# Attention and expert kernel on one core: the next batch's queries one step ahead in a second buffer, its row turns too, and the memory turns woven with the weighted sum

## The chip, the cores and the metric

The kernel runs on one core of a Trainium2 chip. The metric is the device time of one execution in microseconds (us). A profiled execution gives one trace, with the start and length of each instruction on TensorE (PE), its weight loads (PEld), VectorE (DVE), ScalarE (ACT), GpSimd (POOL) and SyncE (SP).

## The reference

16 batches, 512 query rows each, 256 features, 1601 memory rows in each batch. Cut to what matters:

```python
xn = layernorm(x)
q = xn @ Wq.T + bq;  k = mem @ Wk.T + bk;  v = mem @ Wv.T + bv
scores = einsum('btd,bsd->bts', q, k) / sqrt(256)
attn = softmax(scores where they are in the top 32 of their row, else -inf)
x = x + (attn @ v) @ Wo.T + bo
# then, with layernorm(x): a shared gated network, and 16 experts
# of which each row uses its 2 best by softmax(x @ Wr)
x = x + shared(x) + sum over the 2 best of gate * expert(x)
```

All is float32. The output is x, 16 x 512 x 256.

## The kernel before, in words

There are three stages: attention with the routing of the rows (to about 1,100 us), the expert tiles, and at the end the shared network with the gathering of expert rows. The change lies in the attention stage alone.

**The attention stage** walks over 64 tiles t of 128 query rows, four to a batch: b = t // 4, and j = t % 4 is the place in the batch. Every engine runs its own `step(t, b, j, par)` in one order written out by hand, and semaphores hold the engines together. `walk` unrolls tiles 0 to 15, runs tiles 16 to 55 in a loop of eight tiles (two batches) for each round, and unrolls the rest. So the loop jumps back four times, each time between a step with j = 3 and one with j = 0 (t = 24, 32, 40, 48).

The projections of queries and keys are folded into one matrix (`Aqk`), and those of values and output into another (`Cvo`). A batch needs: its rows normalised (`xn`), turned so that features lie on partitions (`xnT`), multiplied to queries (`qT`), and its memory rows turned (`memT`).

In step t the engines do this:

- **TensorE** multiplies the scores of tile t into four PSUM banks (L1361); turns the masked probabilities of tile t-2 in four groups of 4, 4, 4 and 1 chunks (`turn_prob`, L1372); applies `Cvo` to the finished tile t-3 (outP, L1419 by way of the helper's L1273); and makes the weighted sum of tile t-2 in two halves of 13 chunks each (`weigh`, L1378), the first half between the turns, the second behind them. Work that is due once a batch is put `beside` these or behind them. All turns go through two PSUM buffers `turnP`, and `give` waits until ScalarE has read the buffer used two turns before (`s_turnread`).
- **ScalarE** copies the scores to SBUF in two pieces (L841, L844), adding the row constant; copies each turned group out of `turnP` (`copy_probT`, L872, and others); takes the exponential of the scores of tile t-1 (`exp_score`, L889), then `exp_rest`: the exponentials of its best 32 and of the scores without the 32 best (L880, L883); copies the finished sum (attT, L921); and does the two layer norms' work: `sums1` (L788, L792), `squares1` (L799), `normed1` (L770), `normed2` (L778).
- **VectorE** finds the top 32 of tile t by four rounds of MAX8 and MATCH_REPLACE8 over 1601 scores (L1102, L1116, L1122, L1127), the last replacement one step later (L1081); adds the finished tile to the residual (L1034), and routes rows.
- **GpSimd** subtracts the exponentials of the rest from those of all scores, in two pieces, which leaves the top 32 (`prob`, L633, `s_masked`), and has the reciprocal roots of the norms, the row constants (L589 to L604) and the scatter of rows (L624).

Before the change, batch b+1 is prepared in the steps of batch b: `squares1` in j = 0, the reciprocal root and `normed1` in j = 1, the turns of the rows in j = 2, and in j = 3 the queries and memory turns: query 0, two memory turns, query 1, six memory turns (`MEM_BEHIND`), each turn followed by two chunks of `weigh` while there are any. `qT` is one buffer, so the queries can be made only after the last scores of the batch. ScalarE's `exp_rest` in j = 3 lies between the first two memory copies and the copy of query 1. `sums1` for batch b+2 lies in j = 3.

Of the kernel before, what the change touches and what calls it, by code (L numbers as in the profile page):

```python
# [5 lines left out]
P = 128  # L6
# [5 lines left out]
ACT = mybir.ActivationFunctionType  # L12
# [6 lines left out]
TPB = 4  # L19
# [20 lines left out]
def since(v, first):  # L40

    return not isinstance(v, int) or v >= first


def live(v, lag, n):

    return not isinstance(v, int) or 0 <= v - lag < n


def xattn_moe_kernel(nc, x, ctx_1024, Wq, bq, Wk, bk, Wv, bv, Wo, bo, Wr, Wg, Wu, Wd, Sg, Su, Sd, out):  # L50
# [40 lines left out]

    MEM_TURNS = DC * NG

    MEM_BEHIND = (0, 1), (2, 3, 4, 5, 6, 7)
    assert NG == 4 and DC == 2 and TPB == 2 * DC

    def rows(c):
# [5 lines left out]
    with ExitStack() as ctx:  # L103
# [113 lines left out]
        def reuse(of, n):  # L217
# [28 lines left out]
        etanh, ehid = (xnT[:, 0, 0:2 * P].rearrange("p (q n) -> p q n", q=2),  # L246
                       xnT[:, 0, 2 * P:4 * P].rearrange("p (q n) -> p q n", q=2))
        staged = xn[:].rearrange("p (q c) f -> p q (c f)", q=2).rearrange("p q (c f) -> p q c f", c=DC)
        flat_probT = probT[:].rearrange("p c n -> p (c n)")
        at[0] = 0  # L250
        iota_t = reuse(flat_probT, TC)
# [281 lines left out]
        def _(pool):  # L533
# [94 lines left out]
            def step(t, b, j, par):  # L628
# [5 lines left out]
                if isinstance(b, int) and b == B + 1 and j == 0:  # L634

                    pool.wait_ge(s_pv, NT)
                    nc.gpsimd.iota(iota_t, pattern=[[P, TC]], base=0, channel_multiplier=1,
                                   allow_small_or_imprecise_dtypes=True).then_inc(s_iota, 1)
                if j == 0 and live(b, 3, B):
                    integers(b - 3, (par + 1) % 2)  # L640
                if j < 2 and live(b, 3, B):
# [2 lines left out]
                if j == 1 and live(b, 2, B):  # L644
# [3 lines left out]
                                            ALU.subtract).then_inc(s_shift, 1)  # L648
                    nc.gpsimd.tensor_tensor(rexp[:, :, E:E + 2], rtop[:, :, 0:2], rtop[:, :, 0:1].to_broadcast([P, TPB, 2]),
                                            ALU.subtract).then_inc(s_shift, 1)  # L650
                if j == 1 and live(b, -1, B):
                    if since(b, 1):
                        rstd_of_squares(b + 1)
                    else:
                        rstd_of(meanvar, rstd, neg_mean_rstd, s_ln, 4 * TPB, s_lnp, LNK)
                if j == 2 and live(b, -1, B):
                    add_bias(b + 1)
                if j == 2 and live(b, 2, B):
# [73 lines left out]
        def _(act):  # L732
# [21 lines left out]
                if c == DC - 1:  # L754
                    signal(s_xnT)

            def copy_qT(c):
                src = take()
                nc.scalar.activation(qT[:, c, :], src[:], ACT.Identity, scale=SCALE,
                                     bias=a_bias[:, c:c + 1]).then_inc(s_turnread, 1)  # L760


# [61 lines left out]
            for i in range(DC):  # L824
                copy_memT(0, i)
            for c in range(DC):
                copy_qT(c)
            for i in range(DC, MEM_TURNS):
                copy_memT(0, i)

            def step(t, b, j, par):
# [19 lines left out]
                def beside(i):  # L851

                    if j == 0 and i <= DC and live(b, 2, B):
                        src = take()
                        if i == 0 and since(b, 3):
                            act.wait_ge(s_keep, b * 16 - 32)
                        if i < DC:
                            nc.scalar.activation(xn2T[:, i, :], src[:], ACT.Copy).then_inc(s_turnread, 1)
                        if i == 2:
                            nc.scalar.activation(logit[:], src[:, 0:TPB * E].rearrange("p (j e) -> p j e", e=E),  # L860
                                                 ACT.Copy).then_inc(s_turnread, 1)
                            signal(s_logit)
                    if j == 2 and i in (1, 2) and live(b, -1, B):
                        copy_xnT(i - 1)
                def copy_probT(g):
                    if live(t, 2, NT):
# [23 lines left out]

                for g in GROUPS[:2]:
                    copy_probT(g)
                if j == 3 and live(b, -2, B):
                    sums1(b + 2, (0, 1))
                if j == 0 and live(b, -1, B) and since(b, 1):
                    squares1(b + 1, (0, 1))
                for i in range(NG - 1):
                    if i + 2 < NG:
                        copy_probT(GROUPS[i + 2])
                    beside(i)  # L900
                exp_score()
                if j != 3:
                    exp_rest()
                if j == 1 and live(b, 2, B):
                    act.wait_ge(s_shift, b * 2 - 2)
                    nc.scalar.activation(rexp[:], rexp[:], ACT.Exp).then_inc(s_rexp, 1)
                beside(NG - 1)
                if j == 3:
                    for i in range(DC):
                        if live(b, -1, B):  # L910
                            copy_qT(i)
                            for m in MEM_BEHIND[i]:
                                copy_memT((par + 1) % 2, m)
                        if i == 0:
                            exp_rest()
                if live(t, 2, NT):
                    act.wait_ge(s_pv, t - 1)
                    if since(t, 3):

                        act.wait_ge(s_proj, t - 2)  # L920
                    nc.scalar.activation(attT[:], pvP[:, 0:D].rearrange("p (c n) -> p c n", c=DC), ACT.Copy).then_inc(s_att, 1)  # L921
                if j == 3 and live(b, -2, B):
                    sums1(b + 2, (2, 3))
                if j == 0 and live(b, -1, B) and since(b, 1):
                    squares1(b + 1, (2, 3))
                if j == 2 and live(b, 2, B):
                    src = take()
                    nc.scalar.activation(rank[:], src[:, 0:TPB * E].rearrange("p (j e) -> p j e", e=E),
                                         ACT.Copy).then_inc(s_turnread, 1)
                    signal(s_rankc)  # L930
                if j == 1 and live(b, -1, B):
                    normed1(b + 1)
                if j == 3 and live(b, 1, B):
                    normed2(b - 1, (par + 1) % 2)
# [334 lines left out]
        def _(pe):  # L1269
            pe.wait_ge(s_const, 11)  # L1270
            def product(to, terms):
                for n, (lhsT, rhs) in enumerate(terms):
                    mm = pe.matmul(to, lhsT, rhs, start=(n == 0), stop=(n == len(terms) - 1))  # L1273
                return mm
# [77 lines left out]
            def step(t, b, j, par):  # L1352
                if live(t, 0, NT):

                    if since(t, 1):
                        pe.wait_ge(s_score, t * 2)
                    for n, (a, z) in enumerate(CHUNKS):
                        if j == 0:

                            pe.wait_ge(s_turnread, turn.now(DC * (NG - 1 - n)))  # L1360
                        mm = product(scoreP[:, 512 * n:512 * n + z - a], [(qT[:, k, j * P:(j + 1) * P], memT[:, par, k, a:z]) for k in range(DC)])  # L1361
                        if z in (HALF, SP):
                            mm.then_inc(s_scored, 1)
                if t == 0:
# [22 lines left out]
                def beside(i):  # L1387


                    if j == 0 and live(b, 2, B):  # L1390
# [5 lines left out]
                        if i == 2:  # L1396
# [6 lines left out]
                                mm = product(to[:, n * E:(n + 1) * E],  # L1403
                                             [(xn2T[:, k, n * P:(n + 1) * P], Wr_sb[:, k, :]) for k in range(DC)])
                            mm.then_inc(s_turn, 1)
                    if j == 2 and i in (1, 2) and live(b, -1, B):
                        if i == 1:
                            pe.wait_ge(s_xn, b * TPB + 2 * TPB)
                        turn_rows(xn_part, i - 1)
# [14 lines left out]
                for i, g in enumerate(GROUPS):  # L1424
# [7 lines left out]
                            copied.append(turn_prob(GROUPS[i + 2]))  # L1432
                    beside(i)
                done = 0
                if j == 3 and live(b, -1, B):
                    for i in range(DC):
                        query(i)
                        for m in MEM_BEHIND[i]:
                            turn_mem(b + 1, (par + 1) % 2, m)
                            if done < SC - 2:  # L1440
                                weigh(1, range(done, done + 2), mq)
                                done += 2
                if live(t, 2, NT):
                    weigh(1, range(done, SC), mq).then_inc(s_pv, 1)
                if j == 2 and live(b, 2, B):
# [138 lines left out]
```

## Time and profile before

| what | value |
|---|---|
| median of 3 runs | 1546.0 us (1543.54 to 1546.55) |
| the profiled execution's own time | 1544.4 us |
| its span, first to last instruction | 1542.7 us |
| mean granted TensorE clock | 0.977 |
| busy share of the span: PE, DVE, ACT, POOL | 95%, 80%, 57%, 53% |

The span is 1.7 us shorter than the execution's own time. A busy share is a mean over three stages with different limits. The length of a matmul in the trace includes its tail, which overlaps the next one, so the pace of TensorE is read from starts and not from lengths. All times in the rows are from the span's start.

### The profile page before, as it was taken

To read this page: it belongs to the slowest core of one execution; us is meant where nothing else is said; L and a number is where in the kernel's file an instruction comes from. 1 tells how busy PE (TensorE), PEld (TensorE's weight loads), DVE (VectorE), ACT (ScalarE), POOL (GpSimd) and SP (SyncE) were. 2 spreads that over 40 slices of the span, in tenths; PEclk is the share of its full clock that TensorE was granted. 3 is DMA by queue.
4 is the path that set the end of the run, shared out by engine and by line. 5 is a ranking of instruction groups with operands and counts; after the bars stand their busy time and mean duration, and the time that the engine had idled before them with its cause. 6 is when DMAs were issued, how large, how long until landed. Compare 5 with 4: busy or idle time off the path is not lost.

```text
span 1542.7 us, 31241 instructions
## 1 busy us (share of the span) xinstructions
PE 1460.1 (95%) x8853; PEld 1167.0 (76%) x8853; DVE 1229.9 (80%) x1927; ACT 876.9 (57%) x1815; POOL 820.1 (53%) x1189
## 2 busy tenths in 40 slices
PE   7799999999999999999999999998559999999997
PEld 4577877777787877878878777777559999965564
DVE  2999999999999999999999999999143333347777
ACT  3566676677767677666766766654226565531110
POOL 3325255656555565555655556553654444457776
PEclk9999999999999999999999999998779999999999
DMA  6001202113021120311113021120566555536665
GB/s 188 1 2 43 71 15 84 54 45 98 10 91 45 55 72 27 98 40 60 56 43 99 15 85 38 47 92 12 184 189 181 172 168 168 168 125 203 204 198 167
DMA packets 116224, 143.18 MB, mean 93 GB/s; under 512 B 10807, under 2 KB 103790, under 8 KB 116078
## 3 DMA queue, kind: packets, MB, share of 16 engines
q1 hardware_dynamic: 81838, 87.86, 18.6%
q0 software_dynamic: 12352, 33.59, 6.8%
q10 hardware_dynamic: 21888, 19.93, 3.8%
q8 instruction: 74, 1.21, 0.3%
q14 instruction: 72, 0.59, 0.1%
HBM read 86.81 MB, written 54.53 MB: 92 GB/s over the span
## 4 chain that ended last, share of the span: by engine, by line
PE 50%; issue 24%; DVE 14%; POOL 8%; ACT 2%; DMA 1%; DVEq 1%; POOLq 0%; SPq 0%; ACTq 0%
PE scoreP L1273 19%; PE pvP L1378 11%; POOL work L726 7%; PE turnP L1273 5%; PE outP L1273 4%; DVE work L1116 4%; PE turnP L1323 3%; DVE work L1127 3%; DVE best L1122 2%; PE turnP L1372 2%; PE pvP L1273 2%; PE turnP L1508 2%; DVE work L1081 2%; PE turnP L1330 1%; POOL expert_in L624 1%
## 5 line engine op out<-in xcount | busy, mean ns | idle before, releaser
L1378 PE MATMUL pvP<-probT,mem 128*128 128x128 f32 (+1 forms) x3328 | 427.2, 276 | 0.0
L1378 PEld LDWEIGHTS pvP<-probT,mem 128*128 128x128 f32 (+1 forms) x3328 | 404.5, 193 | 5.0 <-issue 1.4
L1122 DVE MAX8 best<-work 128x8 f32<-128x1601 f32 x192 | 350.1, 1823 | 14.2 <-DVE work L1116 5.3
L1273 PE MATMUL scoreP<-memT,qT 128*128 128x512 f32 (+1 forms) x1024 | 356.0, 500 | 0.8 <-ACT work L844 0.8
L633 POOL TENSOR_TENSOR work<-work 128x1024 f32<-128x1024 f32 (+1 forms) x128 | 220.4, 1744 | 227.5 <-ACT work L883 225.9
L1273 PEld LDWEIGHTS scoreP<-memT,qT 128*128 128x128 f32 x1024 | 188.6, 189 | 145.7 <-issue 123.4
L1127 DVE MATCH_REPLACE8 work<-best,work 128x1601 f32<-128x1601 f32 x128 | 231.8, 1811 | 0.8 <-issue 0.8
L872 ACT ACTIVATE probT<-turnP 128x512 f32<-128x512 f32 (+1 forms) x256 | 125.0, 515 | 108.8 <-PE turnP L1372 108.8
L1273 PEld LDWEIGHTS scoreP<-qT,xn 128*128 128x128 f32 x1152 | 151.8, 193 | 9.6 <-ACT qT L951 1.8
L1203 DVE SCALAR_TENSOR_TENSOR xnT<-xnT,scoreP 128x128 f32<-128x128 f32 x144 | 41.4, 288 | 143.7 <-ACT xnT L947 142.4
L1273 PE MATMUL scoreP<-qT,xn 128*128 128x128 f32 x1152 | 153.4, 276 | 0.4
L624 POOL DMA_INDIRECT expert_in<-xn,slot_i x128 | 129.1, 1009 | 45.4 <-issue 32.0
L726 POOL DMA_INDIRECT work<-expert_out,gidx x128 | 126.5, 988 | 47.9 <-issue 47.9
L1102 DVE MAX8 best<-work 128x8 f32<-128x1601 f32 x64 | 116.0, 1812 | 36.9 <-ACT work L844 36.4
L1372 PE MATMUL turnP<-ident,work 128*128 128x128 f32 (+1 forms) x832 | 125.5, 278 | 14.4 <-issue 7.6
L841 ACT ACTIVATE work<-scoreP,rowc 128x1024 f32<-128x1024 f32 x64 | 71.4, 1115 | 98.7 <-PE scoreP L1273 92.7
L705 POOL COPY xn<-work 128x256 f32 x144 | 57.9, 402 | 123.2 <-issue 91.2
L1372 PEld LDWEIGHTS turnP<-ident,work 128*128 128x128 f32 (+1 forms) x832 | 101.2, 144 | 25.0 <-issue 8.1
L1081 DVE MATCH_REPLACE8 work<-best,work 128x1601 f32<-128x1601 f32 x64 | 115.9, 1811 | 0.0
L1116 DVE MATCH_REPLACE8 work<-best,work 128x1601 f32<-128x1601 f32 x64 | 115.9, 1811 | 0.0
L1273 PE MATMUL scoreP<-memT,Sgu_sb 128*128 128x512 f32 x256 | 112.5, 592 | 0.0
L883 ACT ACTIVATE work<-work,negmax 128x1601 f32<-128x1601 f32 x64 | 103.6, 1618 | 10.7 <-DVE work L1081 10.7
(173 smaller groups left out, 2164.1 us busy)
## 6 DMA issues: line engine op xcount, KB each, us to landing
mem<-in_ctx_dram SPq DMA_DIRECT2D x16, 1536.0 KB
mem<-expert_in SPq DMA_DIRECT2D x144, 128.0 KB, 2.1
expert_out<-work ACTq DMA_DIRECT2D x144, 128.0 KB, 1.8
res<-in_x_dram SPq DMA_DIRECT2D x16, 512.0 KB, 4.1
kept<-xn2T SPq DMA_DIRECT2D x16, 512.0 KB, 3.0
memT<-kept SPq DMA_DIRECT2D x16, 512.0 KB, 3.9
out_dram<-res SPq DMA_DIRECT2D x15, 512.0 KB, 3.3
expert_in<-xn,slot_i POOLq DMA_INDIRECT x128, 2.4
```

What stands on the lines that cost most here:

```text
L624: nc.gpsimd.indirect_dma_start(out=expert_in[:, :], out_offset=bass.IndirectOffsetOnAxis(ap=slot_i[:, q, n, k:k + 1], axis=0), in_=xn2[:, ...
L633: nc.gpsimd.tensor_tensor(prob[:, a:z], prob[:, a:z], rest[:, j % 2, a:z], ALU.subtract).then_inc(s_masked, 1)
L726: nc.gpsimd.indirect_dma_start(out=gath[:, h * TPB + r, k, :], out_offset=None, in_=expert_out[:, :], in_offset=bass.IndirectOffsetOnAxis( ...
L872: nc.scalar.activation(probT[0:r, g[0]:g[-1] + 1, :], src[0:r, 0:len(g) * P].rearrange("p (c n) -> p c n", n=P), ACT.Copy).then_inc(s_turn ...
L1081: nc.vector.match_replace(rest[:, q, :], best[:, q, 8 * ROUNDS - 8:8 * ROUNDS], rest[:, q, :], GONE).then_inc(s_last, 1)
L1102: nc.vector.max(best[:, q, 0:8], score[:, q, :]).then_inc(s_topk, 1)
L1116: nc.vector.match_replace(rest[:, q, :], best[:, q, 0:8], score[:, q, :], GONE).then_inc(s_topk, 1)
L1122: nc.vector.max(b8, rest[:, q, :]).then_inc(s_topk, 1)
L1127: nc.vector.match_replace(rest[:, q, :], b8, rest[:, q, :], GONE).then_inc(s_topk, 1)
L1273: mm = pe.matmul(to, lhsT, rhs, start=(n == 0), stop=(n == len(terms) - 1))
L1372: mm = pe.transpose(to[0:rows(c), n * P:(n + 1) * P], prob[:, c * P:c * P + rows(c)], ident[:])
L1378: mm = pe.matmul(pvP[:, h * P:(h + 1) * P], mem[0:rows(c), mq, c, h * P:(h + 1) * P], probT[0:rows(c), c, :], start=(c == 0), stop=(c == S ...
```

## The change

- `qT` gets a second buffer: the SBUF tile `hid`, which the attention stage doesn't use otherwise. Batch b uses buffer par = b % 2.
- The next batch's row turns move from j = 2 to j = 1, its two queries from j = 3 to j = 2, where six chunks of `weigh` lie between them and seven behind.
- What comes before them moves one step too: `sums1` for b+2 to j = 2, `squares1` for b+2 to j = 3, the reciprocal root on GpSimd and `normed1` to j = 0.
- In j = 3 TensorE makes the eight memory turns in one row, with 2, 2, 2, 2, 2, 1, 1 and 0 chunks of `weigh` behind them. ScalarE copies all eight, and `exp_rest` of this step comes only after them.

```diff
-    MEM_BEHIND = (0, 1), (2, 3, 4, 5, 6, 7)
+    WOVEN = (2, 2, 2, 2, 2, 1, 1, 0)
+        qTs = [qT, hid]
GpSimd:
+                if j == 0 and live(b, -1, B):
+                    (rstd_of_squares(b + 1), or rstd_of for batch 1; ahead of integers and scatter)
-                if j == 1 and live(b, -1, B):
-                    (the same)
ScalarE:
-                nc.scalar.activation(qT[:, c, :], src[:], ACT.Identity, scale=SCALE,
+                nc.scalar.activation(qTs[q][:, c, :], src[:], ACT.Identity, scale=SCALE,
-                    if j == 2 and i in (1, 2) and live(b, -1, B):
+                    if j == 1 and i in (1, 2) and live(b, -1, B):
                         copy_xnT(i - 1)
-                if j == 3 and live(b, -2, B):
-                    sums1(b + 2, (0, 1))
-                if j == 0 and live(b, -1, B) and since(b, 1):
-                    squares1(b + 1, (0, 1))
+                if j == 2 and live(b, -2, B):
+                    sums1(b + 2, (0, 1))
+                if j == 3 and live(b, -2, B):
+                    squares1(b + 2, (0, 1))
...
                 exp_score()
+                if j == 2 and live(b, -1, B):
+                    copy_qT(0, (par + 1) % 2)
                 if j != 3:
                     exp_rest()
+                if j == 2 and live(b, -1, B):
+                    copy_qT(1, (par + 1) % 2)
...
                 if j == 3:
-                    for i in range(DC):
-                        if live(b, -1, B):
-                            copy_qT(i)
-                            for m in MEM_BEHIND[i]:
-                                copy_memT((par + 1) % 2, m)
-                        if i == 0:
-                            exp_rest()
+                    if live(b, -1, B):
+                        for m in range(MEM_TURNS):
+                            copy_memT((par + 1) % 2, m)
+                    exp_rest()
(then attT; the second halves of sums1 in j == 2 and of squares1 in j == 3;
 normed1(b + 1) in j == 0 instead of j == 1; normed2 in j == 3 as before)
TensorE:
-(qT[:, k, j * P:(j + 1) * P], memT[:, par, k, a:z])
+(qTs[par][:, k, j * P:(j + 1) * P], memT[:, par, k, a:z])
-                    if j == 2 and i in (1, 2) and live(b, -1, B):
+                    if j == 1 and i in (1, 2) and live(b, -1, B):
                         (turn_rows of xn)
+                if j == 2 and live(b, -1, B):
+                    query(0)
+                    if live(t, 2, NT):
+                        weigh(1, range(SC // 2), mq)
+                        done = SC // 2
+                    query(1)
                 if j == 3 and live(b, -1, B):
-                    for i in range(DC):
-                        query(i)
-                        for m in MEM_BEHIND[i]:
-                            turn_mem(b + 1, (par + 1) % 2, m)
-                            if done < SC - 2:
-                                weigh(1, range(done, done + 2), mq)
-                                done += 2
+                    for m in range(MEM_TURNS):
+                        turn_mem(b + 1, (par + 1) % 2, m)
+                        if WOVEN[m]:
+                            weigh(1, range(done, done + WOVEN[m]), mq)
+                            done += WOVEN[m]
```

## Rows read from the trace of the kernel before

**Rows 1.** Busy time by engine in the window of one batch, granted clock, DMA.

```profile
561.00:627.00 66.00, 65.64 (x415) 52.63 (x415) 63.37 (x87) 46.00 (x87) 36.30 (x47) 1.00 0.19 60
```

**Rows 2.** Timeline of TensorE, steps t = 33 to 37: start, length, instruction, idle before.

```profile
561.14 5.55 PE L1273 MATMUL scoreP<-memT,qT 128*128 128x512 f32 x16
...
600.36 1.88 PE L1273 MATMUL turnP<-xnT,Aqk 128*128 128x512 f32 x4
602.08 0.60 PE L1323 MATMUL turnP<-ident,mem 128*128 128x128 f32 x4
...
608.58 0.60 PE L1323 MATMUL turnP<-ident,mem 128*128 128x128 f32 x4
...
609.46 0.22 PE L1323 MATMUL turnP<-ident,mem 65*128 65x65 f32 x1
609.87 0.28 PE L1323 MATMUL turnP<-ident,mem 65*128 65x65 f32 x1 [0.18 <-ACT memT L749]
...
610.26 5.55 PE L1273 MATMUL scoreP<-memT,qT 128*128 128x512 f32 x16
...
626.45 5.55 PE L1273 MATMUL scoreP<-memT,qT 128*128 128x512 f32 x16
```

**Rows 3.** TensorE's waits from 300 to 1,000 us: us in total, times, longest.

```profile
PE outP L1273 <- DVE res L1034: 3.5, 9, 0.5
```

**Rows 4.** Timeline of ScalarE, from t = 35 to t = 37.

```profile
604.21 0.31 ACT L880 ACTIVATE best_exp<-best,negmax 128x32 f32<-128x32 f32 x1
...
606.03 0.67 ACT L759 ACTIVATE qT<-turnP,a_bias 128x512 f32<-128x512 f32 x1
...
610.18 0.23 ACT L749 ACTIVATE memT<-turnP 128x65 f32<-128x65 f32 x1 [0.23 <-PE turnP L1323]
610.46 0.38 ACT L921 ACTIVATE attT<-pvP 128x256 f32<-128x256 f32 x1
610.74 0.41 ACT L788 ACTIVATE passed_by<-res 128x256 f32 x1
...
611.95 2.08 ACT L778 ACTIVATE xn<-res,neg_mean_rstd,rstd 128x256 f32 x4
614.05 1.11 ACT L841 ACTIVATE work<-scoreP,rowc 128x1024 f32<-128x1024 f32 x1
615.84 0.74 ACT L844 ACTIVATE work<-scoreP,rowc 128x578 f32<-128x578 f32 x1 [0.67 <-PE scoreP L1273]
...
627.46 0.49 ACT L799 ACTIVATE passed_by<-res,minus_mean 128x256 f32 x1
```

**Rows 5.** Timeline of ScalarE where the loop jumps back (t = 31 to t = 32).

```profile
546.45 2.07 ACT L778 ACTIVATE xn<-res,neg_mean_rstd,rstd 128x256 f32 x4
549.62 1.11 ACT L841 ACTIVATE work<-scoreP,rowc 128x1024 f32<-128x1024 f32 x1 [1.10 <-issue]
550.63 0.73 ACT L844 ACTIVATE work<-scoreP,rowc 128x578 f32<-128x578 f32 x1
```

**Rows 6.** Timeline of TensorE, the scores of t = 32.

```profile
544.76 5.55 PE L1273 MATMUL scoreP<-memT,qT 128*128 128x512 f32 x16
```

**Rows 7.** Timeline of VectorE, first MAX8 of t = 8 and of t = 36.

```profile
158.32 1.83 DVE L1102 MAX8 best<-work 128x8 f32<-128x1601 f32 x1 [1.32 <-ACT work L844]
...
617.12 1.83 DVE L1102 MAX8 best<-work 128x8 f32<-128x1601 f32 x1 [1.50 <-ACT work L844]
```

**Rows 8.** Timeline of GpSimd, the masking in step t = 36.

```profile
609.82 3.74 POOL L633 TENSOR_TENSOR work<-work 128x1024 f32<-128x1024 f32 x2
```

**Rows 9.** Timeline of TensorE: outP of t = 6, scores of t = 7, 8 and 60.

```profile
121.47 1.10 PE L1273 MATMUL outP<-Cvo,attT 128*128 128x256 f32 x4 [0.83 <-DVE res L1034]
...
129.63 5.55 PE L1273 MATMUL scoreP<-memT,qT 128*128 128x512 f32 x16
...
151.82 5.55 PE L1273 MATMUL scoreP<-memT,qT 128*128 128x512 f32 x16
...
1003.78 1.45 PE L1273 MATMUL scoreP<-memT,qT 128*128 128x512 f32 x3
```

More of the change, by code:

```diff
@@ L638, in step @@
                                    allow_small_or_imprecise_dtypes=True).then_inc(s_iota, 1)
+                if j == 0 and live(b, -1, B):
+                    if since(b, 1):
+                        rstd_of_squares(b + 1)
+                    else:
+                        rstd_of(meanvar, rstd, neg_mean_rstd, s_ln, 4 * TPB, s_lnp, LNK)
                 if j == 0 and live(b, 3, B):
@@ L650, in step @@
                                             ALU.subtract).then_inc(s_shift, 1)
-                if j == 1 and live(b, -1, B):
[L652 to L655, printed above, removed]
                 if j == 2 and live(b, -1, B):
@@ L755, in copy_xnT, with copy_qT @@
                     signal(s_xnT)
-            def copy_qT(c):
+            def copy_qT(c, q):
                 src = take()
-                nc.scalar.activation(qT[:, c, :], src[:], ACT.Identity, scale=SCALE,
+                nc.scalar.activation(qTs[q][:, c, :], src[:], ACT.Identity, scale=SCALE,
                                      bias=a_bias[:, c:c + 1]).then_inc(s_turnread, 1)
@@ L826, in _ @@
             for c in range(DC):
-                copy_qT(c)
+                copy_qT(c, 0)
             for i in range(DC, MEM_TURNS):
@@ L921, in step @@
                     nc.scalar.activation(attT[:], pvP[:, 0:D].rearrange("p (c n) -> p c n", c=DC), ACT.Copy).then_inc(s_att, 1)
+                if j == 2 and live(b, -2, B):
+                    sums1(b + 2, (2, 3))
                 if j == 3 and live(b, -2, B):
-                    sums1(b + 2, (2, 3))
-                if j == 0 and live(b, -1, B) and since(b, 1):
-                    squares1(b + 1, (2, 3))
+                    squares1(b + 2, (2, 3))
                 if j == 2 and live(b, 2, B):
@@ L930, in step @@
                     signal(s_rankc)
-                if j == 1 and live(b, -1, B):
+                if j == 0 and live(b, -1, B):
                     normed1(b + 1)
@@ L1360, in step @@
                             pe.wait_ge(s_turnread, turn.now(DC * (NG - 1 - n)))
-                        mm = product(scoreP[:, 512 * n:512 * n + z - a], [(qT[:, k, j * P:(j + 1) * P], memT[:, par, k, a:z]) for k in range(DC)])
+                        mm = product(scoreP[:, 512 * n:512 * n + z - a], [(qTs[par][:, k, j * P:(j + 1) * P], memT[:, par, k, a:z]) for k in range(DC)])
                         if z in (HALF, SP):
```

## The prediction

> **What bounds the kernel now.** I read the page first, then the busy time by window, TensorE's waits, and the timelines of each engine over one batch. In the window of one batch TensorE is busy 65.64 of 66.00 us at the full clock (granted 1.00, so 2.4 GHz), VectorE 63.37, ScalarE 46.00, GpSimd 36.30 [rows 1]. So TensorE sets the pace and VectorE is close behind. From one batch's first scores to the next's I take starts at the same place: 561.14 to 626.45 is 65.31 us [rows 2]; over the 13 batches from t = 8 to t = 60 the mean is (1003.78 - 151.82) / 13 = 65.54 us [rows 9].
>
> The timelines then show where TensorE's small gaps lie. (a) outP waits for VectorE's residual, 3.5 us in nine batches of the ten up to 1,000 us, or 0.35 us a batch [rows 3]. It comes about because the step with j = 3 is long on TensorE and the others short, while VectorE's four steps are about equal. VectorE falls back in the short steps, and in the long one gets ahead of TensorE and must wait, 1.50 us before its first MAX8 of the next batch [rows 7]. (b) Beside the queries: from 602.08 to 610.26 are 8.18 us. In it are one query (1.72, from 600.36 to 602.08), six times a memory turn with two chunks (0.88, from 608.58 to 609.46), two turns of 65 rows (0.11 each) and the last chunk with its tail (about 0.28), 7.5 us. Of the other 0.7, 0.3 stands before the last turn, which waits for ScalarE's copy, and 0.38 beside the queries [rows 2]. (c) Where the loop jumps back ScalarE starts its score copy 1.10 us late with nothing to wait for [rows 5], and the step becomes 16.38 us (544.76 to 561.14) instead of 16.19 (610.26 to 626.45), 0.19 us longer [rows 2, 6].
>
> VectorE's own work is 65.31 - 1.50 = 63.8 us a batch [rows 2, 7]. TensorE's without the gaps (a), (b beside the queries) and (c) is 65.54 - 0.35 - 0.38 - 4/13 x 0.19 = 64.75 us. So nothing can win more than 0.8 us a batch, 10 us in all, and VectorE would not stop that.
>
> **TensorE's part.** No product, turn or copy is added or removed. The batch's steps only become more equal: j = 3 gives away two queries (3.44 us), j = 2 gets them and gives the row turns to j = 1. VectorE then no longer falls back behind outP, which takes gap (a), 0.35. The memory turns stand alone, which takes the 0.38 beside the queries. The gap before the last turn stays: the old and the new order both put about 1.0 us between the turn two places before it and itself, and the copy of that one needs 1.3. The new query in j = 2 waits for nothing: its buffers were turned groups 2 and 3, copied long before, and ScalarE copies query 0 before it turns to `exp_rest`. Result 64.75 us.
>
> **ScalarE's part, where the price is.** Before, `exp_rest` of j = 3 lies inside the stretch of queries, where ScalarE has time: it costs 1.82 us (604.21 to 606.03) and ends 4.2 us before the next batch's scores at 610.26 [rows 2, 4]. After, it stands behind the last memory copy, on a chain in which ScalarE has no slack at all: the last copy starts at 610.18; attT at 610.46 (0.28 to the next); `sums1` to 611.95; `normed2` to 614.05 (2.10), and there the score copy of the new batch starts without a pause, 3.79 us after its scores began [rows 4]. What the new chain takes, from the start of TensorE's batch: last copy ends at about +0.13; `exp_rest` 1.82; attT 0.28; two squares of 0.50 each (0.49 in the row, with the read of the sum behind it) in place of the two sums with the mean, so 0.99 instead of 1.21; `normed2` 2.08. Sum: +5.30. The copy's first piece takes 1.01 (549.62 to 550.63), so L844 starts at +6.31 where it started at 615.84 - 610.26 = +5.58 [rows 2, 4, 5]. That is 0.73 us late.
>
> Queued behind L844 on ScalarE are the copies of turned probabilities, and TensorE's first `weigh` waits for the first of them. How much of a delay TensorE feels, the loop's back edge shows: there L844 starts at 550.63 - 544.76 = +5.87, 0.29 late, and the step is 0.19 longer. So the first 0.10 us is free and the rest is paid in full [rows 5, 6]. For 0.73 late that is 0.63 us in each of the 13 batches. On the four back edges the 1.10 us after `normed2` comes on top, as `normed2` is still the last work ahead of the jump: L844 at +7.4, and 1.73 us. I take the 1.10 in full, since in the row it follows the end of `normed2` at 548.52; below it could be nothing, if the jump's work ran under the longer chain.
>
> For this place the Trainium skill has two rules. Advanced Engine Details and Errata, Control Flow Timing, puts an unconditional branch at about 51 ns; the row shows 1.10 us, and the measurement decides. Runtime: NRT & Kernel Launch, Instruction fetch mechanics, says that a taken branch to a place outside the present window must wait for a fetch, which agrees with the row. By the first alone the back edges would each cost about 1.05 us less, 4.2 us in all.
>
> **The loop's batches together.** Nine of 64.75 + 0.63 = 65.38 and four of 64.75 + 1.73 = 66.48 make 854.3 us, against 851.96 before: +2.4 us. By another count of the same timeline (the batch of rows 2, 65.31 less its own outP wait of 0.31 and 0.30 beside the queries, 64.6 to 64.7) it is +0.7. I take +1.5.
>
> **The start.** Up to t = 8 VectorE, which starts late, sets the pace: outP waits for it (0.83 at 121.47), and it has its first idle time only at t = 8, 1.32 us [rows 7, 9]. There the change wins: after outP of t = 6 at 121.47 TensorE needs 8.16 us to the scores of t = 7 now, and 8.16 - 0.87 (two row turns, each half a turn-and-chunks pair) + 3.44 = 10.73 after; then a step with j = 3 of 16.7 us in place of 22.19. The scores of t = 8 begin at 121.47 + 10.73 + 16.7 = 148.9 instead of 151.82: 2.9 us earlier, and VectorE can follow to within its 1.3 us of idle and the lag it had. I take -3.0. At the end nothing moves: batch 15 has no next one.
>
> **What else moves, at no cost.** GpSimd's mask waits for `exp_rest`: now it starts at 609.82, held up by the row constants; after, at +2.0, and its first piece (about 2.1 of the 3.74) is done at +4.1, where TensorE turns at +5.4, so 1.3 us stay [rows 2, 8]. The reciprocal root (4 small operations, some 1.9 us) goes ahead of integers and scatter, in time in which GpSimd waits for VectorE's slots; GpSimd is busy 36 of 66 us [rows 1]. `normed1` in j = 0 (2.1 us) replaces four squares (2.0) there. The loads of x and memory keep their places in SyncE's queue; the sums for b+2 need x one step sooner, still some 8 us behind its issue. Without these covers each would cost at most its own length, 2 us a batch.
>
> Sum: +1.5 - 3.0 = -1.5 us. The profiled execution was 1544.4 (span 1542.7), 1.6 below the median, so it goes to 1542.9, and the median of 1546.0 to **1544.5 us**.
>
> **The rivals.** *A, as worked out:* -1.5, own range -5 to +2, as 0.15 us on the chain's end is worth 2 us over 13 batches. Chance 0.5. *B, the moved exponential is hidden or cheap:* if the 1.10 at the back edge runs under the chain, the sum is -1.5 - 4 x 1.1 = -6; if TensorE feels no delay at all, another 13 x 0.63 less, -14. For it: the copies of probabilities have some slack; against: L844 at +5.87 already costs. This is also the place of the skill's 51 ns branch. Chance 0.24. *C, slower:* the hand-overs in ScalarE's chain (copy to `exp_rest` to attT to squares to `normed2`) each take a little more than back to back, and all of it is paid on TensorE. From 0.12 us a batch it is no gain, from 0.36 it is slower by over 0.2%; at 0.5 it is +5 (1551). For it: small pauses of 0.1 to 0.3 stand between dependent operations in the same stretch (the copy at 610.18 ends at 610.41, attT starts at 610.46; the last turn waits 0.18); against: normed2 to L841 is back to back [rows 2, 4]. Chance 0.16. *D, the start gives nothing:* VectorE's late start sets t = 8 all the same, +1.5. Chance 0.1.
>
> **How the numbers follow.** A measurement of this kernel tells a change of about 0.2%, 3.1 us, from none. Faster by more than that: B 0.23 and the lower part of A 0.12, 0.35. Slower: C 0.13, A and D 0.03 together, 0.16. Within: 0.49. The range takes A and D whole, the back-edge case of B and most of C: 1538 to 1549.5; A's own is 1541 to 1546.5.
>
> **What would show it.** Right: outP's waits for the residual gone from 300 to 1,000 us; VectorE's idle time before the first MAX8 of a batch about 1 us, and not zero; ScalarE's L841 with j = 0 at +5.3 after TensorE's first score, +6.4 on four of them; the step with j = 0 at 16.8 and 17.9 us, j = 3 at 16.7, j = 2 at 17.3; TensorE waiting in j = 0 for ScalarE's probT copies, which appears nowhere now. Wrong: L841 still at +3.8, or TensorE's steps with j = 0 at 16.2 us (B); j = 0 above 17.2 without a back edge (C); outP waits in other steps, or memory turns that wait for their copies one by one.

## The result and the profile after

| what | before | after |
|---|---|---|
| median of 4 runs each | 1544.77 us (1543.32 to 1546.55) | 1534.18 us (1534.1 to 1534.3) |
| ratio, 95% interval | | 0.9941 (0.9929 to 0.9954) |
| the profiled execution | 1544.4 us | 1534.12 us |
| its span | 1542.7 us | 1532.4 us |

The change makes the kernel 0.6% faster, 10.6 us, where 1.5 us were predicted. The time lies below the range (1538 to 1549.5).

The busy time of one batch in the changed kernel (columns as in [rows 1]):

```profile
605.00:671.00 66.00, 65.72 (x415) 52.82 (x415) 64.38 (x87) 45.89 (x90) 37.37 (x52) 1.00 0.18 58
```

TensorE still sets the pace at the full clock; VectorE has gone from 63.37 to 64.38 of 66 us and has hardly any idle time left.

Timeline of TensorE in the changed kernel, the batch that answers to [rows 2], from t = 35 to t = 37 (the lines of the code have moved by 3 to 4; the scores now read `hid` in every second batch):

```profile
599.15 0.60 PE L1327 MATMUL turnP<-ident,mem 128*128 128x128 f32 x4
...
603.57 0.60 PE L1327 MATMUL turnP<-ident,mem 128*128 128x128 f32 x4
...
604.23 0.22 PE L1327 MATMUL turnP<-ident,mem 65*128 65x65 f32 x1
...
604.86 0.28 PE L1327 MATMUL turnP<-ident,mem 65*128 65x65 f32 x1
...
605.25 5.55 PE L1277 MATMUL scoreP<-memT,hid 128*128 128x512 f32 x16
...
612.69 1.13 PE L1382 MATMUL pvP<-probT,mem 128*128 128x128 f32 x8 [0.15 <-ACT probT L875]
...
621.83 1.45 PE L1277 MATMUL scoreP<-memT,hid 128*128 128x512 f32 x3
```

The step with j = 0 takes 621.83 - 605.25 = 16.58 us, 0.39 more than in [rows 2], and in it stands the wait that was foretold: the first chunks of the weighted sum wait for ScalarE's copy of the probabilities. The row gives 0.15 us of idle time; counted in starts, these chunks come 612.69 - 605.25 = 7.44 us after the scores, where they come after 7.12 in the kernel before, and their own record is 0.07 longer (1.13 instead of 1.06). Together that is the 0.39. The steps with j = 1, 2 and 3 take 14.35, 17.30 and 16.72 us. The sum is 64.95 us a batch in the mean, and no batch from t = 8 on is more than 0.05 off it; before it was 65.54 in the mean.

Timeline of ScalarE in the same place, which answers to [rows 4]:

```profile
605.17 0.23 ACT L752 ACTIVATE memT<-turnP 128x65 f32<-128x65 f32 x1 [0.25 <-PE turnP L1327]
605.29 0.31 ACT L883 ACTIVATE best_exp<-best,negmax 128x32 f32<-128x32 f32 x1
...
607.12 0.37 ACT L925 ACTIVATE attT<-pvP 128x256 f32<-128x256 f32 x1
607.38 0.50 ACT L802 ACTIVATE passed_by<-res,minus_mean 128x256 f32 x1
...
608.37 2.07 ACT L781 ACTIVATE xn<-res,neg_mean_rstd,rstd 128x256 f32 x4
610.33 1.11 ACT L844 ACTIVATE work<-scoreP,rowc 128x1024 f32<-128x1024 f32 x1
611.33 0.73 ACT L847 ACTIVATE work<-scoreP,rowc 128x578 f32<-128x578 f32 x1
```

From the last memory copy to the new batch's first score copy nothing stands idle. That copy starts 610.33 - 605.25 = 5.08 us after TensorE's first score (3.79 in [rows 4]; 5.30 predicted).

The same chain where the loop jumps back, t = 31 to t = 32, which answers to [rows 5], and under it TensorE there ([rows 6]):

```profile
543.42 2.07 ACT L781 ACTIVATE xn<-res,neg_mean_rstd,rstd 128x256 f32 x4
545.38 1.11 ACT L844 ACTIVATE work<-scoreP,rowc 128x1024 f32<-128x1024 f32 x1
```

```profile
540.30 5.55 PE L1277 MATMUL scoreP<-memT,qT 128*128 128x512 f32 x16
...
547.74 1.13 PE L1382 MATMUL pvP<-probT,mem 128*128 128x128 f32 x8 [0.15 <-ACT probT L875]
```

This is where the prediction fails. The 1.10 us of issue are gone. The copy starts at 545.38 - 540.30 = +5.08 as in every other batch, not at +6.4, and the step takes 16.58 us too.

TensorE's and VectorE's waits from 300 to 1,000 us in the changed kernel (TensorE's answer to [rows 3]), and below them VectorE's longest in the kernel before, from 300 to 960 us:

```profile
PE pvP L1382 <- ACT probT L875: 1.1, 7, 0.2
```

```profile
DVE best L1106 <- issue: 7.6, 6, 1.9
DVE best L1106 <- ACT work L847: 1.8, 2, 1.4
```

```profile
DVE best L1102 <- ACT work L844: 16.0, 10, 2.0
```

outP no longer waits for a residual. VectorE waited 16.0 us for ScalarE's score copies in the stretch from 300 to 960 us before; now it is 1.8 in the longer one. What it has left is 7.6 us in which nothing is waited for, mostly at the loop's back edges.

### The profile page after: what moved, and what is told of

It reads as the page before. It is cut to its first block, busy times and chain, and to the rows that moved or that the text cites. A ratio compares the mean times of both kernels' runs of the same rounds, so it can differ in the third digit from the quotient of the medians.

```text
span 1532.4 us, 31241 instructions
## 1 busy us (share of the span) xinstructions
PE 1459.7 (95%) x8853; PEld 1172.1 (76%) x8853; DVE 1229.7 (80%) x1927; ACT 873.4 (57%) x1815; POOL 819.0 (53%) x1189
## 4 chain that ended last, share of the span: by engine, by line
PE 54%; issue 18%; POOL 17%; DVE 6%; ACT 3%; POOLq 1%; DMA 1%; SPq 0%; DVEq 0%; ACTq 0%
PE scoreP L1277 22%; PE pvP L1382 14%; POOL work L729 6%; PE outP L1277 4%; PE turnP L1277 4%; PE turnP L1376 3%; POOL expert_in L627 3%; POOL work L636 2%; PE pvP L1277 2%; PE turnP L1516 2%; POOL xn L597 2%; DVE best L1126 1%; DVE work L1131 1%; PE turnP L1327 1%; POOL xn L592 1%
## 5 line engine op out<-in xcount | busy, mean ns | idle before, releaser
L1382 PE MATMUL pvP<-probT,mem 128*128 128x128 f32 (+1 forms) x3328 | 435.1, 277 | 2.0 <-ACT probT L875 1.4
L1382 PEld LDWEIGHTS pvP<-probT,mem 128*128 128x128 f32 (+1 forms) x3328 | 410.7, 193 | 24.4 <-issue 21.1
L1277 PE MATMUL scoreP<-memT,qT 128*128 128x289 f32 (+1 forms) x512 | 178.1, 500 | 0.5 <-ACT work L847 0.5
L1277 PE MATMUL scoreP<-memT,hid 128*128 128x289 f32 (+1 forms) x512 | 177.9, 500 | 0.0
L1277 PEld LDWEIGHTS scoreP<-memT,qT 128*128 128x128 f32 x512 | 94.4, 189 | 73.0 <-issue 61.8
L1277 PEld LDWEIGHTS scoreP<-memT,hid 128*128 128x128 f32 x512 | 94.4, 189 | 71.9 <-issue 61.5
L844 ACT ACTIVATE work<-scoreP,rowc 128x1024 f32<-128x1024 f32 x64 | 71.1, 1111 | 86.0 <-PE scoreP L1277 73.3
```

The lines of the kernel that those rows point to most:

```text
L1382: mm = pe.matmul(pvP[:, h * P:(h + 1) * P], mem[0:rows(c), mq, c, h * P:(h + 1) * P], probT[0:rows(c), c, :], start=(c == 0), stop=(c == S ...
```

## The experiments

Each was timed beside the kernel before on the same chip, in two rounds, in which that took 1543.40 us (self wait, exponential inside, squares 3 and 1, other weave) and 1543.33 us (the others). Steps are read as the distance from TensorE's first score of a tile to that of the next; "+" is the distance from TensorE's first score of the batch. The last column is the time from TensorE's first scores of t = 0 to those of t = 60, in each profile: it leaves out the prologue, which differs by up to 2.5 us among these profiles, and it stands for one execution of each kernel.

| kernel | median us | ratio to before (95%) | copy at, ordinary / back edge | j = 0, ordinary / back edge | j = 3 | batch, mean | t = 0 to 60 |
|---|---|---|---|---|---|---|---|
| before | 1543.4 | 1 | +3.8 / +4.9 | 16.19 / 16.38 to 16.43 | 20.75 to 21.28 | 65.54 | 977.8 |
| changed | 1534.2 | 0.9941 (0.9929 to 0.9954) | +5.1 / +5.1 | 16.58 / 16.58 | 16.72 | 64.95 | 967.3 |
| self wait | 1543.2 | 0.9998 (0.9987 to 1.0008) | +5.2 to +5.5 / +6.6 to +6.9 | 16.7 to 17.0 / 18.1 to 20.1 | 16.72 | 65.95 | 979.9 |
| exponential behind, alone | 1553.4 | 1.0061 (1.0044 to 1.0078) | +5.1 to +5.3 / +6.6 to +6.8 | 16.6 to 16.8 / 18.1 to 18.3 | 20.6 to 21.2 | 66.29 | 987.3 |
| mean later, alone | 1543.5 | 1.0004 (0.9992 to 1.0016) | +3.8 / +4.0 to +4.2 | 16.19 / 16.19 | 20.74 to 21.27 | 65.51 | 977.4 |
| exponential inside | 1541.4 | 0.9988 (0.9979 to 0.9998) | +3.8 / +3.8 to +3.9 | 16.19 / 16.19 | 17.72 | 65.56 | 975.8 |
| squares 3 and 1 | 1528.4 | 0.9901 (0.9885 to 0.9918) | +4.6 / +4.6 | 16.19 / 16.19 | 16.72 | 64.65 | 963.4 |
| other weave | 1528.6 | 0.9902 (0.9885 to 0.9918) | +5.1 / +5.1 | 16.58 / 16.58 | 16.40 | 64.71 | 963.5 |
| both | 1528.2 | 0.9901 (0.9885 to 0.9918) | +4.6 / +4.6 | 16.19 / 16.19 | 16.40 | 64.52 | 961.4 |

The changed kernel's row is from the first comparison, where the kernel before took 1544.77 us. It was not timed again beside the variants, so its median and theirs can't be subtracted directly: below, a variant is set against the changed kernel by the last column, and by how far each lies under its own kernel before (10.6 us for the changed one).

### Where the price of the back edge went

Before the change, ScalarE's end of j = 3 holds a wait for its own sums, in front of the mean (`sums1`, `act.wait_ge(s_sum, ...)`). The change moves that wait to j = 2 along with `sums1`. The first experiment puts such a wait back.

```diff
                 if j == 3 and live(b, -2, B):
                     squares1(b + 2, (2, 3))
+                    act.wait_ge(s_square, b * TPB + TPB)
```

> The changed kernel, with one wait more on ScalarE: ahead of normed2 in j = 3 it waits for its own last square to be finished. In the kernel before, such a wait (for its own sums, ahead of the mean) stood in the same place and ScalarE's first score copy came 1.1 us late at the loop's back edges; in the changed kernel it stood elsewhere and the copy came at +5.08 at back edges and elsewhere alike. Theory T1: ScalarE's sequencer reads ahead and takes the jump while queued work still runs, unless a wait for own work holds it; then the jump's work (some 3.4 us from the wait's end to the copy) shows. It expects the first score copy of the batch at about +5.2 in ordinary batches and about +6.6 at the four back edges, TensorE's step with j = 0 there about 18.0 us instead of 16.58, and the time 5 to 7 us above the changed kernel's (about 1540). Rival T2: the jump's work ends at a fixed place after TensorE's first score, about +4.9, whatever stands in ScalarE's chain; it expects +5.1 to +5.3 at back edges too and no more than 1 to 2 us in time (about 1535.5).

Timeline of ScalarE in this kernel, t = 31 to t = 32 (TensorE's first score at 541.23):

```profile
544.66 2.08 ACT L781 ACTIVATE xn<-res,neg_mean_rstd,rstd 128x256 f32 x4 [0.22 <-ACT passed_by L802]
547.85 1.11 ACT L844 ACTIVATE work<-scoreP,rowc 128x1024 f32<-128x1024 f32 x1 [1.11 <-DVE best L1127]
```

The hole after `normed2` is back, 1.11 us. The row names VectorE's last MAX8 of the tile before as releaser. It ended 0.3 us before the copy, but the copy doesn't wait for it: in the changed kernel the same MAX8 runs from 544.79, and the copy starts in the middle of it, at 545.38.

```profile
544.79 1.81 DVE L1126 MAX8 best<-work 128x8 f32<-128x1601 f32 x1
```

The copy starts 547.85 - 541.23 = +6.62 at this back edge and at +5.51 in the loop's ordinary batches. T1 is right. From t = 8 to t = 60 this kernel needs 13.0 us more than the changed one: 10.1 at the four back edges (18.31, 18.14, 20.06 and 19.95 us instead of 16.58), 2.9 in the others, where the wait itself costs 0.14 us in the unrolled part and 0.33 to 0.42 in the loop, and all of it reaches TensorE. Why it costs more inside the loop the runs don't show. That is more than T1's 5 to 7, by the ordinary batches and by two back edges of 20 us (last section). The medians put it at 10.4 us: this kernel lies 0.2 us under its own kernel before, the changed one 10.6. One wait for own work takes back the gain of the whole change.

The second takes the kernel before and does one part of the change alone.

```diff
                             for m in MEM_BEHIND[i]:
                                 copy_memT((par + 1) % 2, m)
-                        if i == 0:
-                            exp_rest()
+                    exp_rest()
```

> The kernel before, with one part of the change alone: exp_rest of j = 3 behind all memory copies. The queries stay in j = 3, and the mean with its wait for ScalarE's own sums stays ahead of normed2. The chain before the next batch's first score copy gets 1.82 us longer, as in the changed kernel: copy at +5.4 in ordinary batches, TensorE's step with j = 0 0.6 to 0.8 us longer, j = 3 shorter by 0.2 to 0.3 beside the queries. Theory T1 (a wait for own work holds the jump): at the four back edges the wait for the sums ends at about +3.3 and the copy starts at +6.6 to +6.9, the step is 18.0; in all 13 x 0.4 + 4 x 1.2 = 10 us slower than the kernel before, about 1553. Rival T2 (a longer chain hides the jump by itself): +5.4 at back edges too, 5 us slower, about 1548.

Timeline of ScalarE, t = 31 to t = 32 (TensorE's first score at 549.51):

```profile
552.57 0.21 ACT L792 ACTIVATE minus_mean<-sums 128x4 f32<-128x4 f32 x1
552.85 2.08 ACT L778 ACTIVATE xn<-res,neg_mean_rstd,rstd 128x256 f32 x4
556.31 1.11 ACT L841 ACTIVATE work<-scoreP,rowc 128x1024 f32<-128x1024 f32 x1 [1.39 <-issue]
```

The copy starts at +6.80, and at +5.33 in ordinary batches; the time is 10 us above that of the kernel before, as T1 has it. A longer chain does not hide the jump by itself. This is the kernel for which the prediction's working on ScalarE was right: with the wait in its old place the 1.1 to 1.4 us at the back edges do come on top.

The third moves the wait and nothing else, in the kernel before.

```diff
-                if ns[-1] == TPB - 1:
-                    act.wait_ge(s_sum, b * TPB - TPB)
-                    nc.scalar.activation(minus_mean[:], sums[:], ...)
+            def mean1(b):
+                (the same two lines)
...
                 if j == 0 and live(b, -1, B) and since(b, 1):
+                    mean1(b + 1)
                     squares1(b + 1, (0, 1))
```

> The kernel before, with only the mean of the sums and its wait for them moved from the end of j = 3 to the next step, ahead of the squares. Nothing else changes. T1 (a wait for own work holds the jump): at the back edges the first score copy starts at +3.8 as in other batches, not at +4.9, the 1.10 us of idle issue are gone and the step with j = 0 is 16.2 there. T2 (the jump costs what it costs): +4.9 stays. In time at most 4 x 0.2 = 0.8 us, no change that can be told.

Timeline of ScalarE, t = 31 to t = 32 (TensorE's first score at 544.35):

```profile
544.55 0.38 ACT L923 ACTIVATE attT<-pvP 128x256 f32<-128x256 f32 x1
...
545.63 2.06 ACT L778 ACTIVATE xn<-res,neg_mean_rstd,rstd 128x256 f32 x4
548.33 1.11 ACT L842 ACTIVATE work<-scoreP,rowc 128x1024 f32<-128x1024 f32 x1 [0.64 <-PE scoreP L1275]
```

The copy starts at +3.98 instead of +4.86, L845 at its old +5.58, and TensorE's step is 16.19 in place of 16.38. T1 had expected +3.8; at the four back edges it is +3.98 to +4.16, so that 0.2 to 0.4 us of the jump still show in ScalarE's copy, but TensorE doesn't feel them. The time doesn't change, as expected.

The kernels together give the mechanism a measure. Before the change the mean starts where its wait for ScalarE's own sums ends:

```profile
546.17 0.20 ACT L792 ACTIVATE minus_mean<-sums 128x4 f32<-128x4 f32 x1
```

From the end of the last wait that can have held ScalarE's sequencer to the first copy behind the jump pass 549.62 - 546.17 = 3.45 us here, and 3.45 to 3.50 at the four back edges. With the wait put back it is 3.19 (544.66 to 547.85; 3.19 to 3.46 at the four), with the exponential behind 3.74 (552.57 to 556.31; 3.49 to 3.74). With the mean moved, the last such wait is probably attT's for TensorE's finished sum, and from attT's start it is 3.78 (544.55 to 548.33; 3.78 to 3.96, and 3.60 to 3.68 in the kernel with the exponential inside). In the changed kernel that wait should be fulfilled at the same place, about +0.2; 3.8 to 4.0 us from there end at +4.0 to +4.2, while ScalarE's own work goes on to +5.08 (and to +4.59 in the kernel with squares 3 and 1, which has no hole either). The Trainium skill (Advanced Engine Details and Errata, Sequencer Loop) has the sequencer push engine instructions into a queue and execute control instructions itself, so that it can be ahead of its engine. The runs agree, as the 1.10 us are gone wherever enough queued work stands ahead of the jump, and show besides that one wait for own work in that stretch brings 1.1 to 1.4 us of idle time back. Two things stay open. How far ahead the sequencer can be was not tested, so a limit on the queued work, and not attT's wait, may start the count in the kernels without a wait for own work. And what the 3.2 to 4.0 us consist of no row shows: the fetch of the jump's target that the Trainium skill describes (Runtime: NRT & Kernel Launch, Instruction fetch mechanics) would fit and wasn't tested by itself.

### The price of the chain's end

Two edits were aimed at TensorE's 0.39 us in j = 0. The first moves one of the two squares behind attT to the front, to the others, where ScalarE stood idle for 0.38 us.

```diff
                 if j == 3 and live(b, -2, B):
-                    squares1(b + 2, (0, 1))
+                    squares1(b + 2, (0, 1, 2))
...
-                    squares1(b + 2, (2, 3))
+                    squares1(b + 2, (3,))
```

> The changed kernel, with three of the four squares of j = 3 in their first place, where ScalarE had 0.38 us idle before the copy of turned group 2, and one in the last place. The chain before the next batch's first score copy becomes 0.5 us shorter. If TensorE's wait in j = 0 (16.58 us instead of 16.19) is the price of that chain's end, as predicted, the copy starts at +4.6, L847 at +5.6, the step returns to 16.2 and the time falls by 13 x 0.39 = 5 us, to about 1529. If the 0.39 has another cause (the place of normed1, GpSimd's masks), the step stays at 16.58 and the time within 1 us of 1534.2. If the group 2 copy is late instead, the step with j = 3 grows by 0.1 to 0.3 and half of the gain is lost.

Timeline of ScalarE, t = 35 to t = 36 (TensorE's first score at 601.47):

```profile
604.09 2.07 ACT L781 ACTIVATE xn<-res,neg_mean_rstd,rstd 128x256 f32 x4
606.06 1.10 ACT L844 ACTIVATE work<-scoreP,rowc 128x1024 f32<-128x1024 f32 x1
607.06 0.74 ACT L847 ACTIVATE work<-scoreP,rowc 128x578 f32<-128x578 f32 x1
```

The copy starts at +4.59, its second piece at +5.59, and the step is 16.19 again. TensorE in the same step:

```profile
608.59 1.05 PE L1382 MATMUL pvP<-probT,mem 128*128 128x128 f32 x8
...
617.66 0.59 PE L1277 MATMUL scoreP<-memT,hid 128*128 128x512 f32 x1
```

The first chunks of the weighted sum again come at +7.12 and wait for nothing. In time 3.8 us are won over the changed kernel in the last column of the table, and 4.4 by the medians, each under its own kernel before. 13 x 0.39 would be 5.1, and 1.2 of it go to outP, which now waits for VectorE in j = 2 behind three back edges (17.64 us in t = 34). So the 0.39 was the price of the chain's end. The rule of the prediction came from two points, L844 at +5.58 for nothing and at +5.87 for 0.19, and later points lie on it: +6.08 costs 0.39 (changed), +6.23 0.53 and +6.51 0.81 (self wait), +6.33 0.63 and, at a back edge, +7.77 2.09 (exponential behind, alone). After the first 0.1 us all of the delay is paid, up to 2 us.

The other puts the exponential back where it was.

```diff
                     if live(b, -1, B):
-                        for m in range(MEM_TURNS):
+                        for m in range(2):
                             copy_memT((par + 1) % 2, m)
                     exp_rest()
+                    if live(b, -1, B):
+                        for m in range(2, MEM_TURNS):
+                            copy_memT((par + 1) % 2, m)
```

> The changed kernel, with exp_rest of j = 3 back in its old place, between the second and the third memory copy; all else as changed. Theory that the exponential must stand behind the turns, since without the queries there is no time between them: turn 4 waits for the copy of turn 2, some 1.0 us of wait for TensorE in j = 3 (17.7 instead of 16.72), while the step with j = 0 returns to 16.2 (0.39 less): +0.6 us for each of 15 batches, +8 to +9 us against the changed kernel, about 1543. Rival, that ScalarE's copies have slack enough among the turns: j = 3 stays under 17.0 and the time falls to about 1530.

Timeline of TensorE, t = 35:

```profile
604.31 0.60 PE L1330 MATMUL turnP<-ident,mem 128*128 128x128 f32 x4
604.74 0.61 PE L1385 MATMUL pvP<-probT,mem 128*128 128x128 f32 x4
606.13 0.66 PE L1330 MATMUL turnP<-ident,mem 128*128 128x128 f32 x4 [0.78 <-ACT memT L752]
```

The fifth turn waits, j = 3 takes 17.72 and j = 0 16.19: 0.61 us a batch lost, 8.6 us in the last column and by the medians too (2.0 us under its own kernel before, instead of 10.6). Once the queries are gone from the memory turns, there is no room for 1.82 us of exponential among them, and behind them is the better place though it costs 0.39.

### The turn that waits for its copy

```diff
-    WOVEN = (2, 2, 2, 2, 2, 1, 1, 0)
+    WOVEN = (2, 2, 2, 1, 1, 2, 2, 0)
```

> The changed kernel with the chunks behind the memory turns as 2, 2, 2, 1, 1, 2, 2, 0 instead of 2, 2, 2, 2, 2, 1, 1, 0. In the changed kernel 0.35 us stand before the last turn, which waits for the copy of turn 5 (about 1.0 us after that turn began, the copy needs 1.3). Now 1.4 us of work lie between them. Expected if that wait is the whole of it: j = 3 at 16.4 instead of 16.72, 15 x 0.3 = 4.5 us less, about 1530; but ScalarE's last copy then ends later relative to TensorE's next step by the same 0.3, so that the chain ahead of the first score copy ends at +5.4 instead of +5.08 and gives the 0.3 back in j = 0 (16.9): then no change, 1534. I hold the second for likelier (0.7).

Timeline of TensorE, end of t = 35:

```profile
599.26 0.22 PE L1327 MATMUL turnP<-ident,mem 65*128 65x65 f32 x1
...
599.82 0.22 PE L1327 MATMUL turnP<-ident,mem 65*128 65x65 f32 x1
```

The last turn no longer waits, and j = 3 is 16.40. What I held for likelier, that j = 0 gives it back, didn't happen: the copy stays at +5.08, since the last turn keeps its distance to the next batch's first score, and the chain starts from there. The time is 3.8 us below the changed kernel's in the last column, 4.2 by the medians, each under its own kernel before; 15 x 0.32 are 4.8, and here too outP waits in j = 2 behind the back edges take a part.

### Both together

> The changed kernel with both edits that helped alone: three squares first and one last, and the weave 2, 2, 2, 1, 1, 2, 2, 0. TensorE alone would then need 16.19 + 14.35 + 17.30 + 16.40 = 64.24 us a batch, 0.7 less than the changed kernel (64.95), 9 us in all, about 1525. But VectorE's own work is 63.9 us, and at the four back edges its first MAX8 starts 1.7 to 2.0 us late with nothing to wait for, which makes 64.4 to 64.5 a batch. I expect that VectorE then sets the pace: outP's waits for the residual come back in some batches, the period is 64.4 to 64.6, and the time 1526 to 1528, so less than the sum of the two gains (15.5 us under the kernel before for each alone would make 21).

Waits of TensorE from 300 to 960 us, and VectorE at the back edge of t = 32:

```profile
PE outP L1277 <- DVE res L1038: 2.8, 3, 1.1
```

```profile
540.39 1.81 DVE L1126 MAX8 best<-work 128x8 f32<-128x1601 f32 x1
...
542.20 0.25 DVE L1079 TENSOR_REDUCE slot<-onehot 128x128 f32 x1
544.14 1.83 DVE L1106 MAX8 best<-work 128x8 f32<-128x1601 f32 x1 [1.68 <-issue]
```

The two gains do not add: 1528.2 us, by the timing no better than either alone (in the last column of the table 2 us better), and 0.2 above the range that I had expected. TensorE's steps are as short as planned (16.19, 14.35, 17.30, 16.40, 64.24 us), but after each back edge VectorE begins its first MAX8 1.7 to 2.0 us late with nothing to wait for, and behind three of them TensorE's outP then waits 0.8 to 1.1 us for the residual in j = 2. The mean batch is 64.52. Three kernels so share the lowest time, 15 us under the kernel before; by these rows the next limit is VectorE with its own jump.

VectorE's jump has the same look as ScalarE's. Its last MAX8 ahead of the jump stands behind a wait for its own last result (`dve.wait_ge(s_topk, ...)`), and from that MAX8's start to the first MAX8 behind the jump pass 544.14 - 540.39 = 3.75 us; over the four back edges of this kernel it is 3.75 to 4.05, in the changed kernel 3.76 to 3.94. That the same mechanism is at work there is my reading, as no run moves VectorE's wait.

## Why the prediction was wrong, point by point

- **What bounds the kernel, and the parts on TensorE:** right, but for the size of the base. The waits of outP are gone, the queries in j = 2 wait for nothing, and the steps came out as worked out: 14.35, 17.30 (17.3) and 16.72 (16.7). The count of the base was too high: 64.75 us, where the steps show 64.95 - 0.39 = 64.56. The view of waits doesn't list the small ones (in t = 15 and 19 outP waits some 0.15 that stand nowhere), so (a) was worth about 0.46 us a batch and not 0.35, and the slower first product behind each wait (0.07) went with it. 13 x 0.19 = 2.5 us, of which the second count of the same timeline had taken back 0.9. The ceiling was too low with it: "nothing can win more than 0.8 us a batch, 10 us in all" counted the wait before the last turn as fixed, and with both edits a batch is 65.54 - 64.52 = 1.02 us shorter, 13.2 us from t = 8 to t = 60.
- **The chain on ScalarE:** right in its order, place and effect, and 0.22 us too long: 5.08 instead of 5.30, 6.08 instead of 6.31. I had added lengths of instructions, but they overlap the next one by about 0.1 each: `normed2` takes 1.96 from its start to the next one's (608.37 to 610.33), the exponentials 1.83 from 605.29, and the first of these starts before the last copy has ended. Worth 9 x 0.24 = 2.2 us in the ordinary batches.
- **The step that failed: "On the four back edges the 1.10 us after `normed2` comes on top".** It had been read from one row, as the distance to the end of `normed2`. The runs show that the row's 1.10 us is the rest of some 3.2 to 3.8 us which begin at the last wait that holds ScalarE's sequencer, and before the change this was ScalarE's wait for its own sums. The diff moves that wait out of the chain (`sums1` from j = 3 to j = 2). I had listed the exchange of sums for squares as 0.22 us less work, and not seen that a wait goes with it. At the back edges j = 0 was to be 17.92 and is 16.58: 4 x 1.34 = 5.4 us, the largest part.
- **The start:** from the first scores of t = 0 to those of t = 8 the time fell from 125.80 to 122.92 us, 2.9 less; 3.0 were predicted. The steps agree too: from outP of t = 6 to the scores of t = 7 are 10.65 us (10.73 worked out), from there to t = 8 16.67 (16.7).
- **The sum of the loop:** from t = 8 to t = 60, 851.96 to 844.34, which is 7.6 less, where 1.5 more was predicted. The terms above, 5.4 + 2.2 + 2.5 - 0.9 = 9.2, account for these 9.1 us. The rest of the span's 10.3 us: TensorE's first scores come 1.6 us later than before (the prologue's twelve products of one column take 2.69 us together and took 1.47; they come as late, at 27.72, in the profile of exponential behind, alone, so this isn't the change's), and behind the last tile's first MAX8 the execution takes 1.4 us less.
- **The rivals:** B held the answer in its first half, the jump's work running under the chain, but for a reason that I had not named, and at 0.24 it was given half the chance of A. "Below it could be nothing" stood in the text; it should have led me to ask what in the chain holds the sequencer. C's dearer hand-overs don't exist: the chain is back to back. D is refuted by the start. VectorE's idle time before the first MAX8 of a batch was to be about 1 us: it is 0.4 to 1.4 in four batches (t = 16, 20, 56, 60), 1.7 to 1.9 at the back edges, and under 0.3 in the others.

## What to carry to other kernels

An idle stretch marked as issue at a loop's back edge can have its beginning earlier than the row shows: look for the last wait that the engine's sequencer had to sit through, above all one for the engine's own result, and move it away from the jump before anything else. When a piece of work is moved, list the waits that move with it as terms of their own. And when two engines are as close as here (VectorE's own work 63.8 us a batch [rows 2, 7], TensorE's 64.24 in the last kernel), a second small gain on the one can be eaten by the other: count its stalls at the jump too.

## What the runs showed of the hardware that was not expected

With the wait for the own squares put back, TensorE waited 1.99 us for a copy at t = 40, and in the stretch behind it ran at a lower clock. Windows of that kernel, before, in and after that stretch (columns as in [rows 1]):

```profile
670.00:682.00 12.00, 10.25 (x55) 7.19 (x53) 9.46 (x13) 9.30 (x21) 8.63 (x17) 1.00 0.01 3
682.00:690.00 8.00, 7.63 (x54) 7.67 (x54) 7.70 (x9) 2.77 (x6) 3.88 (x4) 0.79 0.19 66
690.00:700.00 10.00, 10.00 (x56) 7.54 (x56) 8.31 (x14) 8.29 (x14) 5.15 (x5) 1.00 0.37 120
```

```profile
682.37 1.13 PE L1383 MATMUL pvP<-probT,mem 128*128 128x128 f32 x8 [1.99 <-ACT probT L875]
...
684.80 1.91 PE L1383 MATMUL pvP<-probT,mem 128*128 128x128 f32 x8
```

The granted clock is 0.79 in the second window, a mean of both levels (1.2 and 2.4 GHz), and eight products that take 1.06 us at the full clock take 1.91. The step took 20.06 us. At t = 48, behind a wait of 1.88 us, it took 19.95, and the granted clock is 0.81 from 817 to 825 us. At t = 24 and 32, behind waits of 1.87 and 1.71 us, the clock stayed at 1.00 and the steps took 18.31 and 18.14. In the kernel with the exponential behind, alone, the four waits at the same places were 1.85, 1.90, 1.64 and 1.66 us, and the clock stayed at 1.00 each time. So a wait of about 2 us on a TensorE that is otherwise hardly idle made the step 3.8 to 3.9 us longer than one without a wait (16.19) in two of eight cases, and the length of the wait alone doesn't decide it: 1.88 us cost the clock and 1.90 did not.
